# Cross-attention scores from an unscaled query in row groups, and full-height bias matmuls, in an eight-core decoder layer

## The chip, the cores and the metric

The kernel runs on 8 cores of one Trainium2 chip, the same program on each, every core with one sequence of the batch. The metric is the device time in microseconds of the slowest core. A core has five engines: TensorE (PE, with its weight loads as PEld), VectorE (DVE), ScalarE (ACT), GpSimd (POOL) and SyncE (SP), which here only issues transfers. They meet at semaphores alone.

## The reference

One decoder layer of three parts, each followed by a norm without weights. For a core x is 256 x 128 and the context 64 x 128.

```
x = norm(x + retention(x))          # 4 heads, rotary q/k of 32, v of 64, decay mask, rms norm, silu gate, @ Wo.T
q, k, v = x @ w_q.T, ctx @ w_k.T, ctx @ w_v.T          # 16 heads of 8
x = norm(x + softmax(q k.T / sqrt(8)) v @ w_o.T)
logits = x @ gate_w.T ; top 2 of the softmax over 8 experts
x = norm(x + (sum of top 2: prob * silu(x @ W_e.T + b_e)) @ combine_w.T)
norm(x) = (x - mean(x)) / sqrt(var(x) + 1e-5)
```

## The kernel before

The 256 tokens are two blocks j = 0, 1 of 128. All weights are loaded once at the start, in packs, by SP and by ACT's queue. There is no planner: each engine's instructions are written out by hand in one list (block.sync, gpsimd, scalar, vector, tensor), in the order in which they run, with a wait_ge on a named semaphore where a value or a PSUM bank is needed. An engine that waits holds everything behind it in its list. PSUM is one tensor bank[128, 8, 512], and functions such as sum1_ps(j) and max_ps(j) name its places. Where an engine would be idle, TensorE runs keep_warm(bank, n), n bf16 matmuls of zeros whose result is not read.

The order around the change, by TensorE's list. Retention ends with ret_out(1). Then come two matmuls for score_proj, which fold w_xq into the block-diagonal key key_bd (made by POOL) and give score_w, 128 rows by 16 heads x 64 keys. ScalarE copies it in two halves to fp32r (score_w_hi, the high part), and DVE (half 0) and POOL (half 1) subtract to get the low part. g_proj(1) gives the second gate; g_T(j) transposes the gated output og, residual_1(j) and ret_proj(j) add x and the projection into sum1. DVE takes stats, moments and variance of sum1, POOL raises the variance to the power -0.5 (power, L267), DVE writes the normalised x1, TensorE transposes it (x1_T) and ACT and DVE split it into a high and a low fp32r part, x1_r. Then

- x_scores(j, m): the scores of token block j by heads, one 512-column fp32r matmul for each half m of the heads; DVE takes the negated row maximum of each head (head_max, L546)
- max_T(j): the maxima transposed; ACT copies them (max_out)
- x_scores_T(n): the scores transposed, keys by tokens, for head pair n, three fp32r matmuls of 256 columns; less_max(m) subtracts the maxima by a matmul with pick; ACT takes the exponential in four pieces (L394)
- av_strips: probabilities times values for a pair of heads, 32 output rows at a time by tile_position; av_T transposes back; DVE divides by the sums (attended), att_T transposes, x_proj projects into sum2.

The second norm is made as the first. Before the experts' matmuls (upper, lower, logits: x2 and the weights in high and low fp32r parts) the expert biases are laid into their banks by biases(j), two fp32r matmuls of 64 rows and 512 columns, whose rows 0 and 32 hold the bias's high and low parts, prepared by POOL (L304, L306). The experts' weights are split by DVE (L568, L570) behind the head maxima.

L684 is the helper mm, so nearly all matmuls carry this line; they are told apart by their tiles. Transposes carry the lines of their own functions (L733 g_T, L792 x1_T, L816 max_T, L864 av_T, L868 att_T, L901 x2_T).

Of the kernel before, what the change touches and what calls it, by code (L numbers as in the profile page):

```python
# [4 lines left out]
F32 = mybir.dt.float32  # L5
F32R = mybir.dt.float32r
# [18 lines left out]
STRIPS = P // STRIP  # L25
E = 8
# [10 lines left out]
state state_kept key_proj value_proj key_kept value_kept key_masked score_proj score_hi score_whole score_lo1 score_lo2  # L37
ret_scores decayed ret_out squared rms_eps rms_rate gated scaled gT gT_kept ret_proj
stats1 moments1 var1_eps rate1 x1_kept x1T x1_hi x1_lo
x_scores max maxT maxT_kept x_scoresT exp av_early av_early_kept av_late av_late_kept av_late_kept_act av inv att attT attT_kept x_proj  # L40
# [9 lines left out]
warm_made ident_made consts_made causal_made decay_made eps_placed v_zeros v_ones out_w_scaled ffn_w_hi ffn_w_lo ident_r_made pick_made  # L50
bias_zeros bias_hi bias_lo ones_made out_stored
# [8 lines left out]
    query=(("ctxT", 2 * XK), ("w_xk", D), ("w_xq", D), ("half_mask", PAIRS)),  # L60
# [7 lines left out]
def post_ln_decoder(nc, a, out):  # L68
    ctx = ExitStack()
    with ctx:  # L70
# [19 lines left out]
        xT, ctxT, half_mask, block_mask = (part["xT_0"], part["xT_1"]), part["ctxT"], part["half_mask"], part["block_mask"]  # L90
# [6 lines left out]
        ident = sb("ident", [P, P])[:, :]  # L97
        w_ret = sb("w_ret", [P, 2, D])
        pick = sb("pick", [XH, PAIRS, 2 * XK], F32R)
        bias_in = sb("bias_in", [64, E * D])  # L100
        bias_r = sb("bias_r", [64, E * D], F32R)
        ones_r = sb("ones_r", [64, P], F32R)
# [27 lines left out]
        x1 = sb("x1", [P, J, D])  # L130
        x1_r = sb("x1_r", [D, 2, T], F32R)
# [6 lines left out]
        key_bd = sb("key_bd", [D, PAIRS, XK])  # L138
        v_bd = sb("v_bd", [P, PAIRS, STRIP])
        score_w = sb("score_w", [D, 2, XH * XK], F32R)  # L140
        score_whole = sb("score_whole_sb", [D, BANK])
        neg_max = sb("neg_max", [P, J, XH])
        maxT = sb("maxT_sb", [XH, T], F32R)
        probsT = sb("probsT", [P, PAIRS, T])
        avT = sb("avT_sb", [P, 2, J, P])
# [29 lines left out]
        QK_BANK, V_BANK, KEY_BANK, STATE_BANK, SCORE_BANK, SCORE_W_BANK, T_BANK = (6, 7), 4, 5, 6, 0, (6, 5), 4  # L175
# [3 lines left out]
        G_BANK, O_BANK, OG_T, SUM1, X1T = (5, 0), (4, 7), (4, 7), (1, 3), (4, 7)  # L179
        S_BANK = (0, 2)  # L180
        MAX_T = AV = SUM3 = (0, 2)
        SUM2 = MIX = (1, 3)
        AV_EARLY, AV_LATE = 4, (5, 6)
        Z_BANK = (4, 6)
# [13 lines left out]
        def sum1_ps(j):  # L198
            return bank[:, SUM1[j], 0:D]

        def x1T_ps(j):
            return bank[:, X1T[j], 0:P]

        def max_ps(j):
            return bank[0:XH, MAX_T[j], 256:256 + P]

# [29 lines left out]
        @block.sync  # L236
        def _(sp):
            sp.dma_start(part["x"][:, :], a["x"]).then_inc(s["x_loaded"], 16)  # L238
            sp.dma_start(part["rope"][:, :], a["rope"]).then_inc(s["rope_loaded"], 16)  # L239
            sp.dma_start(part["query"][:, :], a["query"]).then_inc(s["query_loaded"], 16)  # L240
            sp.wait_ge(s["bias_zeros"], 1)
            for row in (0, 32):
                sp.dma_start(bias_in[row:row + 1, :], a["bias"]).then_inc(s["bias_loaded"], 16)
            sp.dma_start(part["ffn"][:, :], a["ffn"]).then_inc(s["ffn_loaded"], 16)
            for j in range(J):
                sp.wait_ge(s["y_kept"], j + 1)
                sp.dma_start(out[:, j, :], y[:, j, :]).then_inc(s["out_stored"], 16)
            sp.wait_ge(s["out_stored"], 16 * J)

        @block.gpsimd  # L250
        def _(pool):
# [8 lines left out]
            pool.memset(v_bd[:, :, :], 0.0).then_inc(s["v_zeros"], 1)  # L260
            pool.memset(bias_in[:, :], 0.0).then_inc(s["bias_zeros"], 1)
            pool.memset(ones_r[:, :].bitcast(F32), 1.0).then_inc(s["ones_made"], 1)
# [6 lines left out]
            def norm_rate(k, j):  # L269
# [17 lines left out]
            pool.tensor_tensor(key_bd[:, :, :], key[:, :].unsqueeze(1).broadcast_to([D, PAIRS, XK]),  # L287
                               half_mask.unsqueeze(2).broadcast_to([D, PAIRS, XK]), ALU.mult).then_inc(s["key_masked"], 1)

            pool.wait_ge(s["consts_made"], 1)  # L290
            for j in range(J):
                power(ssq_eps[:, j, :], rms[:, j, :], s["rms_eps"], s["rms_rate"], j + 1)
            norm_rate(1, 0)
            norm_rate(1, 1)

            pool.wait_ge(s["score_hi"], 2)
            pool.wait_ge(s["score_whole"], 1)
            pool.tensor_tensor(score_w[:, 1, BANK:], score_whole[:, :], score_w[:, 0, BANK:].bitcast(F32), ALU.subtract).then_inc(s["score_lo2"], 1)  # L300

            pool.wait_ge(s["score_lo2"], 1)
            pool.wait_ge(s["bias_loaded"], 32)
            pool.tensor_copy(bias_r[:, :], bias_in[:, :]).then_inc(s["bias_hi"], 1)  # L304
            pool.wait_ge(s["bias_hi"], 1)
            pool.tensor_tensor(bias_r[32:64, :], bias_in[32:64, :], bias_r[32:64, :].bitcast(F32), ALU.subtract).then_inc(s["bias_lo"], 1)  # L306

            pool.wait_ge(s["bias_lo"], 1)
# [13 lines left out]
        def _(act):  # L322
# [37 lines left out]
            def score_w_hi(m):  # L360
                act.wait_ge(s["score_proj"], m + 1)
                act.activation(score_w[:, 0, m * BANK:(m + 1) * BANK], bank[:, SCORE_W_BANK[m], :], ACT.Copy).then_inc(s["score_hi"], 1)

            def x1_hi(j):
                act.wait_ge(s["x1T"], j + 1)
                act.activation(x1_r[:, 0, j * P:(j + 1) * P], x1T_ps(j), ACT.Copy).then_inc(s["x1_hi"], 1)
# [5 lines left out]
            score_w_hi(0)  # L372
            gate_out(1)
            g_out(0)
            score_w_hi(1)
            g_out(1)
            act.wait_ge(s["value_proj"], 1)
            act.wait_ge(s["v_zeros"], 1)
            for w in range(2):
                rows = slice(XK * w, XK * w + XK)  # L380
                act.activation(v_bd[rows, :, VW * w:VW * w + XD], value_ps[rows, :].rearrange("p (n w c) -> p n w c", w=2, c=XD)[:, :, w, :],
                               ACT.Copy).then_inc(s["value_kept"], 1)
            act.activation(score_whole[:, :], bank[:, SCORE_W_BANK[1], :], ACT.Copy).then_inc(s["score_whole"], 1)
            x1_hi(0)
            x1_hi(1)
            act.wait_ge(s["ident_made"], 2)
            act.activation(pick[:, :, :].rearrange("h n (w k) -> h (n w) k", k=XK), ident[0:XH, 0:XH].unsqueeze(2).broadcast_to([XH, XH, XK]), ACT.Copy).then_inc(s["pick_made"], 1)
            act.preload_act_table_set("exp_and_others")
            max_out(0)
            max_out(1)  # L390

            for m in range(4):
                act.wait_ge(s["x_scoresT"], m + 1)
                act.activation(probsT[:, 2 * m:2 * m + 2, :], bank[:, T_BANK + m, :].rearrange("p (n t) -> p n t", t=T), ACT.Exp).then_inc(s["exp"], 1)  # L394
            act.wait_ge(s["av_late"], 2)
            act.activation(avT[:, 1, 1, :], av_late_ps(1), ACT.Copy).then_inc(s["av_late_kept_act"], 1)
# [47 lines left out]
        def _(dve):  # L444
# [59 lines left out]
            dve.tensor_scalar(w_ret[:, :, :], w_ret_o, norm_w[:, 0:1], RV ** 0.5, ALU.mult, ALU.mult).then_inc(s["out_w_scaled"], 1)  # L504
# [18 lines left out]
            gated(0)  # L523
            sums_eps(1)
# [18 lines left out]
            def head_max(j, m):  # L543

                dve.wait_ge(s["x_scores"], 2 * j + m + 1)
                dve.tensor_reduce(neg_max[:, j, 8 * m:8 * m + 8], bank[:, S_BANK[j] + m, :].rearrange("p (n k) -> p n k", k=XK),  # L546
                                  AX.X, ALU.max, negate=True).then_inc(s["max"], 1)

            stats1(0)
            moments(1, 0)  # L550
            variance(1, 0)
            stats1(1)
            normalise(1, 0, x1[:, 0, :], sum1_ps(0), "x1_kept")
            moments(1, 1)
# [479 lines left out]
```

## Time and profile before

| | us |
|---|---|
| median of 3 runs | 47.49 (47.26 to 47.59) |
| the profiled execution | 47.55 |
| its span, slowest core (4) | 45.5 |
| spans of the other cores | 44.5 to 45.3 |
| TensorE busy | 38.3 (84%) |
| DVE, ACT, POOL busy | 26.7, 19.6, 17.0 |

The span runs from the first to the last instruction of a core; the time of the execution holds 2.05 us more around it. The 84% of TensorE hold 51 keep_warm matmuls, 14 of them before the first input is there. All times below are microseconds from the span's start on core 4.

### The profile page before, as it was taken

Reading aid. Unit: us, or ns where it says so; the run is one execution under the profiler, and the core shown is the slowest. Engines: PE = TensorE matmul, PEld = TensorE weight load, DVE = VectorE, ACT = ScalarE, POOL = GpSimd, SP = SyncE. Lnnn points to the kernel's source line nnn. Section 1 sums busy time; section 2 is a strip of 40 time slices with the busy share of each in tenths; the row PEclk is TensorE's granted clock in tenths of the full one; section 3 lists DMA queues with packets and bytes.
Section 4 is the critical chain, followed back from the end, with each engine's and each line's share of the span. In section 5 each row is a group of like instructions: output and inputs, shape, how many; then the busy total and the mean of one; then the engine's idle time right before and its main releaser. Section 6 shows DMA issues by size and latency. Waiting matters only on the chain.

```text
span 45.5 us, 782 instructions; the slowest of 8 cores (44.5 to 45.5 us)
## 1 busy us (share of the span) xinstructions
PE 38.3 (84%) x257; PEld 28.1 (62%) x257; DVE 26.7 (59%) x95; ACT 19.6 (43%) x45; POOL 17.0 (37%) x32
## 2 busy tenths in 40 slices
PE   0998949399999999999999999999979999895000
PEld 0765634169965978476997856765459889682000
DVE  0000694639537482998999933738745989917620
ACT  0029036310635928208984952078032999240000
POOL 4980790054176204399993000004400029100800
PEclk9999999999999999999999999999999999999996
DMA  0299998700000000000000000000000000000022
GB/s 0 37 299 171 190 184 257 273 30 8 0 0 0 0 14 0 0 7 0 0 0 0 0 0 0 0 0 14 0 0 0 0 0 0 0 0 0 0 58 58
DMA packets 1591, 1.82 MB, mean 40 GB/s; under 512 B 306, under 2 KB 1458, under 8 KB 1588
## 3 DMA queue, kind: packets, MB, share of 16 engines
q1 hardware_dynamic: 868, 1.12, 9.6%
q10 hardware_dynamic: 720, 0.66, 5.9%
q8 instruction: 2, 0.03, 0.3%
q14 instruction: 1, 0.01, 0.1%
HBM read 1.65 MB, written 0.13 MB: 39 GB/s over the span
## 4 chain that ended last, share of the span: by engine, by line
PE 61%; DMA 16%; DVE 6%; ACT 4%; issue 3%; SPq 2%; POOL 1%; POOLq 1%
PE bank L684 56%; DMA query_pack<-query_dram 16%; ACT h_sb L414 2%; DVE ln_stats L447 2%; DVE acc L660 2%; PE bank L864 2%; ACT diag L435 1%; POOL ln_rate L267 1%; POOLq L70 1%; PE bank L733 1%; PE bank L792 1%; PE bank L868 1%; SPq L239 1%; DVE y L463 1%; SPq L238 1%
## 5 line engine op out<-in xcount | busy, mean ns | idle before, releaser
L684 PE MATMUL bank<-warm 128*128 128x256 bf16 x51 | 8.5, 309 | 1.1 <-POOL warm L252 1.1
L267 POOL TENSOR_TENSOR ln_rate<-ln_var,minus_half 128x1 f32<-128x1 f32 x6 | 3.2, 544 | 13.6 <-DVE ln_var L458 13.5
L684 PEld LDWEIGHTS bank<-warm 128*128 128x128 bf16 x51 | 5.5, 113 | 2.7 <-POOL warm L252 1.1
L684 PE MATMUL bank<-ffn_r,x_r 128*128 128x512 f32 (+1 forms) x18 | 3.7, 353 | 0.3 <-ACT x_r L404 0.3
L471 DVE TENSOR_TENSOR by_cos<-bank,rope_pack 128x256 f32<-128x256 f32 x2 | 0.8, 422 | 5.0 <-PE bank L684 5.0
L447 DVE BATCH_NORM_STATS2 ln_stats<-bank 128x6 f32<-128x128 f32 x6 | 1.8, 297 | 3.0 <-PE bank L684 3.0
L684 PE MATMUL bank<-x_r,score_w 128*128 128x256 f32 x24 | 3.5, 292 | 0.0
L684 PEld LDWEIGHTS bank<-ffn_r,x_r 128*128 128x128 f32 x18 | 2.8, 189 | 0.9 <-ACT x_r L404 0.5
L317 POOL TENSOR_TENSOR diag<-ident,w_all 128x128 f32<-128x128 f32 x4 | 1.5, 412 | 4.9 <-DVE w_all L648 4.9
L684 PEld LDWEIGHTS bank<-x_r,score_w 128*128 128x128 f32 x24 | 3.2, 189 | 0.2
L267 POOL TENSOR_TENSOR rms<-ssq_eps,minus_half 128x4 f32<-128x4 f32 x2 | 2.2, 1080 | 2.3 <-DVE ssq_eps L509 2.3
L414 ACT ACTIVATE h_sb<-bank 128x512 f32<-128x512 f32 x4 | 2.4, 593 | 1.3 <-PE bank L684 1.2
L328 ACT ACT_TABLE_LOAD x1 | 1.3, 1283 | 3.2 <-issue 3.2
L394 ACT ACTIVATE probsT<-bank 128x512 f32<-128x512 f32 x4 | 2.2, 596 | 1.1 <-PE bank L684 1.1
L546 DVE TENSOR_REDUCE neg_max<-bank 128x8 f32<-128x512 f32 x4 | 2.6, 682 | 0.0
L306 POOL TENSOR_TENSOR bias_r<-bias_in,bias_r 32x1024 fp32r<-32x1024 f32 x1 | 2.4, 2387 | 0.1
L684 PE MATMUL bank<-diag,h_sb 128*128 128x128 f32 x16 | 2.3, 284 | 0.0
L287 POOL TENSOR_TENSOR key_bd<-key,query_pack 128x512 f32<-128x512 f32 x1 | 1.0, 1042 | 2.9 <-ACT key L355 2.9
L684 PEld LDWEIGHTS bank<-v,ret_probs 128*128 128x128 f32 x16 | 2.0, 191 | 0.2
L684 PE MATMUL bank<-v,ret_probs 128*128 128x64 f32 x16 | 2.1, 274 | 0.0
L684 PEld LDWEIGHTS bank<-diag,h_sb 128*128 128x128 f32 x16 | 2.0, 191 | 0.1
L660 DVE SCALAR_TENSOR_TENSOR acc<-h_sb,w_all,acc 128x128 f32<-128x128 f32 x6 | 2.0, 393 | 0.0
(129 smaller groups left out, 82.0 us busy)
## 6 DMA issues: line engine op xcount, KB each, us to landing
ffn_pack<-ffn_dram SPq DMA_DIRECT2D x1, 580.0 KB, 7.3
query_pack<-query_dram SPq DMA_DIRECT2D x1, 196.0 KB, 7.1
mid_pack<-mid_dram ACTq DMA_DIRECT2D x1, 132.0 KB, 6.9
out_w_pack<-out_w_dram ACTq DMA_DIRECT2D x1, 128.5 KB, 7.0
w_qk_pack<-w_qk_dram ACTq DMA_DIRECT2D x1, 128.0 KB, 3.3
x_pack<-x_dram SPq DMA_DIRECT2D x1, 128.0 KB, 3.1
w_v_pack<-w_v_dram ACTq DMA_DIRECT2D x1, 128.0 KB, 3.7
w_g_pack<-w_g_dram ACTq DMA_DIRECT2D x1, 128.0 KB, 7.3
```

The lines of the kernel that those rows point to most:

```text
L267: pool.tensor_tensor(rate, var_eps, minus_half[:, 0:var_eps.shape[-1]], ALU.pow).then_inc(done, 1)
L287: pool.tensor_tensor(key_bd[:, :, :], key[:, :].unsqueeze(1).broadcast_to([D, PAIRS, XK]), half_mask.unsqueeze(2).broadcast_to([D, PAIRS, ...
L306: pool.tensor_tensor(bias_r[32:64, :], bias_in[32:64, :], bias_r[32:64, :].bitcast(F32), ALU.subtract).then_inc(s["bias_lo"], 1)
L317: pool.tensor_tensor(diag[:, j, e, :], ident, w_all[:, j, e:e + 1].broadcast_to([P, P]), ALU.mult).then_inc(s["w_diag"], 1)
L328: act.preload_act_table_set("silu_and_others")
L394: act.activation(probsT[:, 2 * m:2 * m + 2, :], bank[:, T_BANK + m, :].rearrange("p (n t) -> p n t", t=T), ACT.Exp).then_inc(s["exp"], 1)
L414: act.activation(h[:, j, 4 * m:4 * m + 4, :], bank[:, Z_BANK[j] + m, :].rearrange("p (e d) -> p e d", d=D), ACT.Silu)\
L447: dve.bn_stats(ln[k - 1]["stats"][:, j, :], tokens).then_inc(s[f"stats{k}"], 1)
L546: dve.tensor_reduce(neg_max[:, j, 8 * m:8 * m + 8], bank[:, S_BANK[j] + m, :].rearrange("p (n k) -> p n k", k=XK), AX.X, ALU.max, negate=T ...
L660: dve.scalar_tensor_tensor(acc[:, j, n, :], h[:, j, e, :], w, acc[:, j, n - 1, :], ALU.mult, ALU.add).then_inc(mixed[j], 1)
L684: return pe.matmul(o, l, r, start=start, stop=stop, **k)
L864: return pe.transpose(av_ps(j)[:, half * P:(half + 1) * P], avT[:, half, j, :], ident)
```

## The change

Scores are no longer made from a folded weight. The query itself is projected, and from a value that the first norm has not yet scaled. Since the norm is (s - mean) times a rate per token, and the rate is positive, the maximum over keys of the unscaled scores times the rate is the maximum of the scaled ones.

- Centring is put into the weights: centre = identity - 1/128 (POOL) in the residual's matmul, and w_ret_c, the output weights less their row means (DVE sum, POOL mean and subtraction), in w_ret. So sum1 has mean 0.
- ret_proj_T(j) makes the same sum transposed, s1T. query_proj(j) multiplies it by w_xq. x_scores(j) is four fp32 matmuls of 32 rows (a group of four heads) and 256 columns, each in its own row group and bank. head_max reads them unscaled, two groups at a time.
- The rate comes in later: rate_row(j) spreads it over all rows by a matmul, ACT copies it, POOL multiplies the query (scaled_query) and s1T (scaled_x1T, for the second residual). diagonal_rate(j) is a diagonal of rates, with which max_T(j) transposes and scales the maxima in one matmul.
- x_scores_T(j, two) and less_max(j) work by row groups, 128 tokens at a time, in fp32 and fp32r; the exponentials are eight of 256 columns; av_strips(j, half) has 128 tokens.
- w_ret, pick, ScalarE's exp table load, the value copies and the split of the experts' weights change their place or their engine (the split goes from DVE to POOL).
- The bias is an fp32 matmul with all 128 rows: bias(j, m) = causal.T @ bias_in, of whose rows only row 0 holds values, 512 columns each, four in all, set between att_T and x_proj. POOL's preparation of the bias and one of its two transfers go. Of the keep_warm calls behind the first inputs two are left, of 2 and 6.

The core of the diff, TensorE's list:

```
-            pe.wait_ge(s["key_masked"], 1)
-            pe.wait_ge(s["gate_kept"], 1)
-            for m in range(2):
-                mm(bank[:, SCORE_W_BANK[m], :], w_xq[half_rows, :], key_bd[half_rows, :, :]..., tile_position=(RV * m, 0))
             pe.wait_ge(s["decayed"], 2 * RH)
             g_proj(1)
+            mm(value_ps, ctxT[:, :], w_xv).then_inc(s["value_proj"], 1)
+            residual_1(0)
             g_T(0)
+            residual_1(1)
+            keep_warm(0, 2)
+            ret_proj_T(0)
+            g_T(1)
+            ret_proj(0)
...
+            query_proj(0)
+            ret_proj(1)
+            ret_proj_T(1)
+            pe.wait_ge(s["key_masked"], 1)
+            x_scores(0)
+            rate_row(0)
+            query_proj(1)
+            pe.wait_ge(s["max"], 1)
+            rate_row(1)
+            pe.wait_ge(s["stats1"], 2)
+            x_scores(1)
+            pe.wait_ge(s["rate_rows_kept"], 2)
+            x_scores_T(0, 0)
+            max_T(0)
+            x_scores_T(0, 1)
+            less_max(0)
+            x_scores_T(1, 0)
+            max_T(1)
+            x_scores_T(1, 1)
+            av_strips(0, 0)
+            less_max(1)
+            av_strips(0, 1)
+            av_T(0, 0)
+            residual_2(0)
+            av_T(0, 1).then_inc(s["av"], 1)
+            residual_2(1)
+            av_strips(1, 0)
...
+            pe.wait_ge(s["ffn_w_lo"], 1)
+            av_strips(1, 1)
+            av_T(1, 0)
+            bias(0, 0)
             att_T(0)
+            av_T(1, 1).then_inc(s["av"], 1)
             x_proj(0)
+            bias(0, 1)
             att_T(1)
+            bias(1, 0)
             x_proj(1)
+            bias(1, 1)
+            keep_warm(AV[1], 6)
             x2_T(0)
             x2_T(1)
```

and its new functions:

```
+            def x_scores(j):
+                pe.wait_ge(s["query_kept"], j + 1)
+                for g in range(GROUPS):
+                    mm(bank[:, S_BANK[j] + g, 0:GROUP * XK], query[rows_of(g), j * P:(j + 1) * P], key_bd[rows_of(g), :, :]...,
+                       tile_position=(ROWS * g, 0)).then_inc(s["x_scores"], 1)
+            def x_scores_T(j, two):
+                pe.wait_ge(s["query_scaled"], j + 1)
+                pe.wait_ge(s["max"], 2 * j + two + 1)
+                for n in range(2):
+                    for g in (2 * two, 2 * two + 1):
+                        mm(scoresT_ps(j, g)[:, n, :], key_bd[rows_of(g), 2 * n:2 * n + 2, :]..., query_s[rows_of(g), j * P:(j + 1) * P], tile_position=(ROWS * g, 0), ...)
+            def bias(j, m):
+                mm(bank[:, Z_BANK[j] + m, :], causal[:, :], bias_in[:, m * BANK:(m + 1) * BANK], stop=False, skip_group_check=True)
```

POOL's list from the first power on: power of the rms (0), pick, power (1), norm_rate(1,0), diagonal_rate(0), norm_rate(1,1), scaled_query(0), diagonal_rate(1), scaled_query(1), scaled_x1T(0) and (1), the split of the experts' weights, norm_rate(2,0) and (2,1). The sums' scaling w_ret stands in DVE's list behind gated(0) and waits there for POOL's w_ret_c.

## Rows read from the trace of the kernel before

**Rows 1.** the chain of waits: shares by engine; a piece by start and length

```profile
PE 61%; DMA 16%; DVE 6%; ACT 4%; issue 3%; SPq 2%; POOL 1%; POOLq 1%
...
30.45 2.57 PE bank L684 x12
```

**Rows 2.** TensorE's timeline, 9 to 18 us: start, length, line, tiles, count

```profile
9.75 0.50 PE L684 MATMUL bank<-rotT_sb 32*128 32x128 f32 x8
10.18 1.10 PE L684 MATMUL bank<-v,ret_probs 128*128 128x64 f32 x8
...
12.97 1.13 PE L684 MATMUL bank<-key_bd,query_pack 64*128 64x512 f32 x4
14.04 0.70 PE L684 MATMUL bank<-w_g_pack,x_pack 128*128 128x256 f32 x2
...
17.21 0.71 PE L684 MATMUL bank<-w_ret,ogT 128*128 128x128 f32 x4
17.76 0.82 PE L684 MATMUL bank<-warm 128*128 128x256 bf16 x6
```

**Rows 3.** TensorE's timeline, 19 to 28.6 us

```profile
19.32 0.73 PE L684 MATMUL bank<-score_w,x_r 128*128 128x512 f32 x2
...
21.55 0.86 PE L684 MATMUL bank<-x_r,score_w 128*128 128x256 f32 x6
...
27.42 0.64 PE L684 MATMUL bank<-probsT,v_bd 128*32 128x128 f32 x16
28.00 0.79 PE L864 MATMUL bank<-ident,avT_sb 128*128 128x128 f32 x4
```

**Rows 4.** TensorE's timeline, 29.2 us to the experts

```profile
29.27 0.33 PE L868 MATMUL bank<-ident,att_sb 128*128 128x128 f32 x1
...
29.96 0.98 PE L684 MATMUL bank<-mid_pack,attT_sb 128*128 128x128 f32 x4
...
32.29 0.73 PE L684 MATMUL bank<-bias_r,ones_r 64*128 64x512 f32 x2
32.95 0.44 PE L901 MATMUL bank<-ident,x 128*128 128x128 f32 x2
33.65 3.72 PE L684 MATMUL bank<-ffn_r,x_r 128*128 128x512 f32 x18 [0.26 <-ACT x_r L404]
```

**Rows 5.** DVE's timeline

```profile
15.79 0.43 DVE L519 TENSOR_TENSOR og<-u,rms 128x256 f32<-128x256 f32 x1
...
21.17 1.88 DVE L546 TENSOR_REDUCE neg_max<-bank 128x8 f32<-128x512 f32 x3
...
30.49 0.30 DVE L447 BATCH_NORM_STATS2 ln_stats<-bank 128x6 f32<-128x128 f32 x1 [0.78 <-PE bank L684]
...
31.91 0.96 DVE L463 TENSOR_SCALAR x<-bank,ln_mv,ln_rate 128x128 f32<-128x128 f32 x2
```

**Rows 6.** ScalarE's timeline

```profile
21.88 1.28 ACT L388 ACT_TABLE_LOAD   x1
...
24.56 1.57 ACT L394 ACTIVATE probsT<-bank 128x512 f32<-128x512 f32 x3 [0.88 <-PE bank L684]
...
29.63 0.28 ACT L400 ACTIVATE attT_sb<-bank 128x128 f32<-128x128 f32 x1 [1.22 <-PE bank L868]
```

**Rows 7.** POOL's timeline

```profile
14.00 1.13 POOL L267 TENSOR_TENSOR rms<-ssq_eps,minus_half 128x4 f32<-128x4 f32 x1 [0.66 <-DVE ssq_eps L509]
17.02 0.55 POOL L267 TENSOR_TENSOR ln_rate<-ln_var,minus_half 128x1 f32<-128x1 f32 x1 [1.89 <-DVE ln_var L458]
...
20.80 1.03 POOL L304 CAST bias_r<-bias_in 64x1024 fp32r<-64x1024 f32 x1
21.92 2.39 POOL L306 TENSOR_TENSOR bias_r<-bias_in,bias_r 32x1024 fp32r<-32x1024 f32 x1
...
37.29 1.52 POOL L317 TENSOR_TENSOR diag<-ident,w_all 128x128 f32<-128x128 f32 x4 [4.86 <-DVE w_all L648]
```

**Rows 8.** one stretch: length, busy and count of PE, PEld, DVE, ACT, POOL, clock

```profile
4.20:9.00 4.80, 3.35 (x21) 2.11 (x21) 3.03 (x8) 1.79 (x5) 1.86 (x3) 1.00 0.82 214
```

More of the change, by code:

```diff
@@ L36 @@
 qk_proj by_cos by_sin rotated rotT rotT_kept k_decayed v_proj g_proj v_kept gate_kept
[L37 removed]
+state state_kept key_proj value_proj key_kept value_kept key_masked
 ret_scores decayed ret_out squared rms_eps rms_rate gated scaled gT gT_kept ret_proj
[L39 to L40 removed]
+centred centred_kept query query_kept stats1 moments1 var1_eps rate1 rate_diag rate_rows rate_rows_kept query_scaled x1T_made
+x_scores max maxT maxT_kept x_scoresT exp av_strips av_strips_kept av_strips_kept_act av inv att attT attT_kept x_proj
 stats2 moments2 var2_eps rate2 x2_kept x2T x2_hi x2_lo
@@ new lines, in less_max @@
+            def less_max(j):
+                pe.wait_ge(s["maxT_kept"], j + 1)
+                for n in range(2):
+                    for g in range(GROUPS):
+                        last = mm(scoresT_ps(j, g)[:, n, :], pick[rows_of(g), 2 * n:2 * n + 2, :].rearrange("p n k -> p (n k)"),
+                                  maxT[rows_of(g), j * P:(j + 1) * P], start=False, stop=n == 1, tile_position=(ROWS * g, 0), skip_group_check=True)
+                        if n == 1:
+                            last.then_inc(s["x_scoresT"], 1)
@@ L852, in _, with residual_2 @@
-            x_scores_T(7)
-            less_max(3)
-            def av_strips(o, pairs, tokens):
-                for c, n in enumerate(pairs):
-                    last = mm(o[c * STRIP:(c + 1) * STRIP, :], v_bd[:, n, :], probsT[:, n, tokens], tile_position=(0, c * STRIP))
-                return last
-            def av_T(j, half):
-                return pe.transpose(av_ps(j)[:, half * P:(half + 1) * P], avT[:, half, j, :], ident)
+            x_scores_T(1, 1)
+            def residual_2(j):
+                pe.wait_ge(s["x1T_made"], j + 1)
+                mm(sum2_ps(j), x1T[:, j * P:(j + 1) * P], ident, stop=False, skip_group_check=True)
@@ new lines, in av_strips, with av_T @@
+            def av_strips(j, half):
+                pe.wait_ge(s["exp"], GROUPS * j + 2 * half + 2)
+                for c in range(STRIPS):
+                    last = mm(av_strips_ps(j, half)[c * STRIP:(c + 1) * STRIP, :], v_bd[:, STRIPS * half + c, :],
+                              probsT[:, STRIPS * half + c, j * P:(j + 1) * P], start=j == 0, tile_position=(0, c * STRIP), skip_group_check=True)
+                last.then_inc(s["av_strips"], 1)
+            def av_T(j, half):
+                if (j, half) == (1, 1):
+                    pe.wait_ge(s["av_strips_kept_act"], 1)
+                else:
+                    pe.wait_ge(s["av_strips_kept"], 2 * j + half + 1)
+                return pe.transpose(av_ps(j)[:, half * P:(half + 1) * P], avT[:, j, half, :], ident)
```

335 lines of the change are left out of this document (159 added, 176 removed).

## The prediction

> **What bounds the kernel now.** I read the chain of waits first, then TensorE's timeline, then the other engines beside it. In the chain [rows 1] the query transfer and then TensorE hold almost everything: up to 12.97 us the changed kernel is the same, apart from off-path work, so the argument starts there. Behind it TensorE is issued nearly without a gap to 33.65, where the expert matmuls begin [rows 2 to 4]. Part of that is filler (keep_warm: 37 matmuls behind 12.97), so "TensorE is busy" does not mean "TensorE sets the end". What does: key weights (12.97), projections (to 17.76), row scores (19.32), transposed scores and maxima (21.55 to 26.26), attention output (to 28.7), x_proj, second norm, and two bias blocks, the second of which (32.29) holds x2_T back to 32.95 though x2 of block 0 is ready by 32.3 [rows 4, 5]. The expert part (33.65 to the end) keeps its instructions; I carry a shift of the 33.65 through to the end one to one.
>
> Units of cost, by start-to-start distances. A 128x128 fp32 matmul is two instructions: two matmuls take 0.55 (17.21 to 17.76), 0.28 each [rows 2]; where several follow I take 0.22, an estimate with the start-up paid once, so 0.107 an instruction. A 128x512 one has four times the columns: 4 x 0.22 = 0.86. The fp32r pair of biases before takes 0.66 (32.29 to 32.95 [rows 4]). From an fp32 matmul's start to its reader is 0.53 (29.96 to DVE at 30.49), from a transpose 0.36 (29.27 [rows 4] to 29.63 on ScalarE); ScalarE's 128x128 copy is 0.28 [rows 6]; the hop back to TensorE is 0.05.
>
> **The change, part by part.**
> Key weights. Removed are score_proj (1.07 us on TensorE, 12.97 to 14.04 [rows 2]), ScalarE's two 0.60 copies and one more, DVE's and POOL's low parts. g_proj(1) starts at 12.97, so gate(1) can start at 13.7 (0.53 and 0.2 for twice the columns behind it) and is done at 14.1, a whole 1.07 earlier. Gating then isn't the last wait: scaled(1) needs POOL's second power, 14.00 to 15.13 [rows 7]. In front of that now stand w_ret_mean (0.1 to 0.5 by the small POOL operations), w_ret_c (about 0.6, from 0.38 for 128 and twice that for 256 columns) and pick (0.3 to 0.5, a quarter of the 1.03 cast [rows 7] at least). Sums of the weights exist at 11.5, so these are done at 12.6; the first power moves 0.3 late, the second 0 to 0.2. Scaled(1) starts 15.2, before 15.79 [rows 5]: 0.5 gained of the 1.07. DVE's extra reduction (0.42) and the moved scaling (0.34) fall into its wait for squared(1) at 13.50; without that cover they would delay the second power by themselves.
>
> Projections. g_T(1) at 15.75. There are now four projection groups, the two new ones, s1T, at 0.55 each: ret_proj_T(0) 15.2, ret_proj(0) 15.97, query_proj(0) 16.52, ret_proj(1) 16.74, ret_proj_T(1) 17.29, ready 17.84. ScalarE's table load (1.28 [rows 6]) moves up to 16.6 to 17.84, ahead of centred_out(1), which its operand makes wait until 18.04 anyway. The removed 1.07 is thus nearly spent: before, ret_proj(1) ended at 17.76.
>
> Row scores. What stood between 17.76 and the first scores (19.32) was the norm's loop: stats, power 0.55, normalise, transpose, copy. Now query(0) is ready at 17.39 and x_scores(0) starts at 17.9: 1.4 early, the heart of the change. Price of four 32-row matmuls of 256 columns: the nearest row is the 32x128 one, eight instructions in 0.43 until the next work [rows 2]; fully serial they would be 0.86, fully parallel 0.21. The two 64-row matmuls at 12.97 took 1.07, serial 1.71, parallel 0.86. Both are parallel plus 0.21. So x_scores is 0.43 + 0.21 = 0.64 (bounds 0.43 and 1.71), and its reader starts 0.9 behind the start. head_max(0,0) (0.65, by 1.88 for three [rows 5]) 18.8 to 19.48; only then rate_row(1) 19.53 and x_scores(1) 19.75 to 20.4. TensorE idles about 0.6 before 19.53. POOL: power 17.85, diagonal 0.4, power until 19.35, then scaled_query(0) at 19.36 to 19.76, diagonal, scaled_query(1) by 20.7: not late.
>
> Transposed scores. x_scores_T(0,0) at 20.4, before 21.55 [rows 3]. The old stretch 21.55 to 26.26 held 24 fp32r matmuls of 256 columns (six in 0.86), 8 less_max matmuls and two transposes: 4.71 over 34, 0.14 each. New on the path: x_scores_T 0.64 or 0.43 where no other tiling precedes (two groups at a time; 0.86 if serial), max_T 0.22, ScalarE's max 0.28, less_max at 0.3 to 1.2 (eight at 0.14 are 1.1 without overlap; I take 0.5, nearest to the 32-row matmuls). By these: max_T(0) 21.05, x_scores_T(0,1) to 21.7, less_max(0) 21.8 to 22.3, x_scores_T(1,0) 22.9, max_T(1) 23.1, x_scores_T(1,1) 23.7, av_strips(0,0) 24.0 (0.29), less_max(1) 24.55. Exps of 128x256 at 0.30 apart (a 512 one is 0.60, 0.49 apart [rows 6]): last one ends at 25.7; before, the strips that read the last ones began at 27.42 [rows 3]. Then av_strips(1,0) and (1,1) to 26.4, before 28.00: 1.3 to 1.6 gained here.
> POOL has the expert weights' conversion now, taken from DVE: cast 1.04 and subtraction 1032 x 2.33 ns = 2.4 (2.39 for 1024 [rows 7]), from 21.5 to 25.0. TensorE waits for it only ahead of av_strips(1,1) at 26.1, so it costs nothing; without that 1 us of cover it costs its lateness. DVE's conversions, now gone, had ended before its next input came, so their going gives nothing.
>
> Biases. Four 128-row fp32 matmuls at 0.86 = 3.4, where there were two blocks of 0.66. They stand in TensorE's queue ahead of att_T(0), att_T(1), x_proj(1) and the rest. av_T(1,0) 26.5; bias 26.6 to 27.5; att_T(0) 27.5 (its input ready at 26.7: 0.8 late); av_T(1,1); x_proj(0) 28.17; bias to 29.25; att_T(1) 29.25; bias to 30.2; x_proj(1) 30.2, or 30.35 with 0.15 for hops that I may have missed; before, it was 30.45 [rows 1]. So nearly all that was gained is returned here. But the last bias and six fillers now run beside the norm: 30.4 to 32.0. x_proj(1) to x2(1) took 2.42 (30.45 in the chain [rows 1], to 32.87 [rows 5]); now POOL's first power is done long ahead (0.13 less): x2(1) at 32.65, x2_T(1) 32.7, experts at 32.8 instead of 33.65.
>
> **Sum.** The expert part starts 0.85 earlier. The profiled execution took 47.55 (span 45.5 and 2.05 around it); 47.55 - 0.85 = 46.7. It stands 0.06 above the median 47.49, which I neglect. Unknowns: less_max -0.4 to +1.4 for both, x_scores -0.4 to +2.1, powers and POOL's small ones +-0.2, bias exact within 0.2.
>
> **Rivals.**
> (A) Slower: changes of tiling cost more than I charge. Mechanism: TensorE empties at each change between 128-row, 32-row and 32-column work. Between x_scores(0) and av_T(1,0) there are 13 such changes, and I charge five with 0.21. If each costs 0.21, eight more are 1.7: 46.7 + 1.7 = 48.4, slower. It decides from 0.85/8 = 0.11 us a change. For it: the 0.21 beyond full overlap in both rows of [rows 2]. Against it: avT follows the 16 column strips (27.42) after 0.58, against 0.43 with four at once, so 0.15 for entering and leaving together [rows 3], and some new changes fall where TensorE waits anyway.
> The Trainium skill, "TensorEngine Tiling (Array Packing)", Key Properties, says that changing the tiling mode, not merely the tile, drains TensorE; by that rule the sum would be the 48.4 of rival A, while the trace agrees only in part: the 0.15 of the strips speaks for a cheaper switch.
> (B) The front gain is kept and biases hide: if DVE and ScalarE hops around att are slower than the bias, or less_max and x_scores reach their low bounds (-0.8), about 45.8.
> (C) POOL binds: its chain of powers, diagonals, products and conversions runs without a pause from 17.85. If its 128x128 operations are 0.2 longer each or its conversion waits on DVE, scaled_query or ffn_w_lo come 0.5 to 1 late: 47.3, no change. For: POOL's spans are rough; against: the rows agree with each other at 0.38 to 0.41.
> (D) The clock falls. The fillers go from 37 to 8, and TensorE has gaps near 19 and 25. Against: 4.2 to 9.0 had TensorE busy for 3.35 of 4.80 us with the clock granted in full [rows 8]. At half clock an attention stretch of 3.5 us becomes up to 3.5 longer: 49 or more.
> (E) The scaled-query path replaces the waits without shortening them, that is x_scores(0) waits for ret_proj_T and query copies 1 us longer than written: 47.6.
>
> **Numbers.** Forecast (gain of 0.4 to 1.3) 0.45; B 0.12; C and E 0.20; A 0.17; D 0.06. The range 45.6 to 48.4 leaves out D, half of A (0.08) and the low end of B, 0.17 in all. About 1% is what a measurement of this kernel can tell from no change. Faster by more than that (below 47.0): the forecast and B, 0.57. Within: C and E and a mild A, 0.22. Slower: the rest of A, and D, 0.21.
>
> **What would show it.** g_proj(1) follows ret_out directly; x_scores(0) near 17.9; four row-group matmuls in 0.6; x_scores_T at 20.4; last exp at 25.7; four bias matmuls of 0.86 before and behind x_proj; experts at 32.8. Wrong if the 32-row blocks each take over 0.9, if the clock leaves full speed before 41 us, or if TensorE waits on POOL.

## The result

The changed kernel takes 46.61 us (median of 10 runs, 46.37 to 46.78), the kernel before 47.45 (10 runs). The ratio is 0.9828, 95% interval [0.9794, 0.9863]: 0.84 us gained. The forecast was 46.7. The profiled execution took 46.95 with a span of 44.9, against 47.55 and 45.5.

Its chain of waits (start, length, what), cut to the pieces that matter:

```profile
1.71 7.39 DMA query_pack<-query_dram
...
18.88 0.70 DVE neg_max L592
...
27.22 0.86 PE bank L725 x2
...
29.87 0.54 POOL ln_rate L280
```

The first of these was, in the chain of the kernel before:

```profile
1.72 7.14 DMA query_pack<-query_dram
```

So the query pack landed 0.25 later on this core in the profile after. The change isn't the cause of it: the transfer is the same, and of the eight cores the first matmul on it started later on three and earlier on five. From that matmul to the end of the span the cores took 36.5 to 36.6 before and 35.7 to 35.9 after. So everything on core 4 is 0.25 late, and 0.6 of shorter span is 0.85 of gain. Below, "less 0.25" puts a time of after beside one of before. The chain has changed its kind: in [rows 1] TensorE held 61%, now 48%, with a row maximum (18.88), a bias matmul (27.22) and the norm's power on POOL (29.87) in it.

TensorE's timeline of after, to the scores (start, length, line, tiles, count):

```profile
12.29 1.00 PE L725 MATMUL bank<-v,ret_probs 128*128 128x64 f32 x8
13.13 0.65 PE L725 MATMUL bank<-w_g_pack,x_pack 128*128 128x256 f32 x2
...
18.02 0.71 PE L725 MATMUL bank<-key_bd,query 32*128 32x256 f32 x8
...
20.04 0.71 PE L725 MATMUL bank<-key_bd,query 32*128 32x256 f32 x8
20.58 0.62 PE L725 MATMUL bank<-query_s,key_bd 32*128 32x128 f32 x8
21.12 0.49 PE L725 MATMUL bank<-rate_diag,neg_max 128*128 128x128 f32 x2
21.54 0.71 PE L725 MATMUL bank<-query_s,key_bd 32*128 32x128 f32 x8
22.07 0.44 PE L725 MATMUL bank<-maxT_sb,pick 32*128 32x128 f32 x8
22.32 0.69 PE L725 MATMUL bank<-query_s,key_bd 32*128 32x128 f32 x8
22.94 0.49 PE L725 MATMUL bank<-rate_diag,neg_max 128*128 128x128 f32 x2
23.36 0.71 PE L725 MATMUL bank<-query_s,key_bd 32*128 32x128 f32 x8
24.00 0.43 PE L725 MATMUL bank<-probsT,v_bd 128*32 128x128 f32 x8
```

g_proj(1) stands right behind ret_out(1), at the place of score_proj in [rows 2]. x_scores(0) starts at 18.02, less 0.25 17.77, where the first scores of [rows 3] started at 19.32.

The row-group matmuls with query_s are x_scores_T, those with rate_diag are max_T, and those with pick are less_max.

The same from the attention's transposes to the experts:

```profile
26.89 0.33 PE L916 MATMUL bank<-ident,avT_sb 128*128 128x128 f32 x1 [0.20 <-DVE avT_sb L614]
27.06 1.02 PE L725 MATMUL bank<-bias_in,causal 128*128 128x512 f32 x2
27.92 0.27 PE L930 MATMUL bank<-ident,att_sb 128*128 128x128 f32 x1
...
28.56 0.49 PE L725 MATMUL bank<-mid_pack,attT_sb 128*128 128x128 f32 x2 [0.26 <-ACT attT_sb L440]
28.88 1.02 PE L725 MATMUL bank<-bias_in,causal 128*128 128x512 f32 x2
29.74 0.27 PE L930 MATMUL bank<-ident,att_sb 128*128 128x128 f32 x1
29.85 1.02 PE L725 MATMUL bank<-bias_in,causal 128*128 128x512 f32 x2
30.71 0.39 PE L725 MATMUL bank<-mid_pack,attT_sb 128*128 128x128 f32 x2
...
33.09 3.71 PE L725 MATMUL bank<-ffn_r,x_r 128*128 128x512 f32 x18
```

The experts start at 33.09, less 0.25 32.84, before 33.65 [rows 4]. x_proj(1), at 30.71 less 0.25 = 30.46, is where it was before, 30.45 [rows 1]. The fp32 bias matmuls (two instructions each) take 0.86 from start to start: 27.06 to 27.92, 28.88 to 29.74, 29.85 to 30.71. The granted clock was 1.00 in every stretch from 4.2 to 40.5.

### The profile page after: what moved, and what is told of

It reads as the page before. It is cut to its first block, busy times and chain, and to the rows that moved or that the text cites. A ratio compares the mean times of both kernels' runs of the same rounds, so it can differ in the third digit from the quotient of the medians.

```text
span 44.9 us, 850 instructions; the slowest of 8 cores (43.6 to 44.9 us)
## 1 busy us (share of the span) xinstructions
PE 37.1 (83%) x284; PEld 27.7 (62%) x284; DVE 23.4 (52%) x93; ACT 17.8 (40%) x46; POOL 19.3 (43%) x41
## 2 busy tenths in 40 slices
DMA packets 1589, 1.82 MB, mean 41 GB/s; under 512 B 305, under 2 KB 1457, under 8 KB 1586
## 3 DMA queue, kind: packets, MB, share of 16 engines
HBM read 1.65 MB, written 0.13 MB: 40 GB/s over the span
## 4 chain that ended last, share of the span: by engine, by line
PE 48%; DMA 16%; DVE 10%; issue 8%; ACT 5%; POOL 4%; SPq 2%; POOLq 1%
PE bank L725 44%; DMA query_pack<-query_dram 16%; POOL ln_rate L280 4%; ACT h_sb L454 2%; DVE ln_stats L487 2%; PE bank L916 2%; DVE acc L701 2%; DVE neg_max L592 2%; ACT diag L475 1%; PE bank L775 1%; POOLq L72 1%; DVE og L559 1%; DVE x L503 1%; SPq L251 1%; DVE y L503 1%
## 5 line engine op out<-in xcount | busy, mean ns | idle before, releaser
L725 PE MATMUL bank<-warm 128*128 128x256 bf16 x22 | 4.4, 366 | 1.1 <-POOL warm L263 1.1
L725 PEld LDWEIGHTS bank<-warm 128*128 128x128 bf16 x22 | 2.7, 128 | 2.4 <-POOL warm L263 1.1
L725 PE MATMUL bank<-bias_in,causal 128*128 128x512 f32 x8 | 4.0, 594 | 0.0
L419 ACT ACTIVATE probsT<-bank 128x256 f32<-128x256 f32 x8 | 2.4, 389 | 1.7 <-PE bank L725 1.7
L725 PE MATMUL bank<-query_s,key_bd 32*128 32x128 f32 x32 | 2.7, 286 | 0.0
L339 POOL TENSOR_TENSOR ffn_r<-ffn_pack,ffn_r 128x1032 fp32r<-128x1032 f32 x1 | 2.4, 2382 | 0.1
L725 PEld LDWEIGHTS bank<-query_s,key_bd 32*128 32x128 f32 x32 | 2.1, 185 | 0.4
```

Source lines behind the costliest of these rows:

```text
L339: pool.tensor_tensor(ffn_r[:, 1, :], ffn_w, ffn_r[:, 0, :].bitcast(F32), ALU.subtract).then_inc(s["ffn_w_lo"], 1)
L419: act.activation(probsT[:, 2 * g:2 * g + 2, tokens], scoresT_ps(j, g), ACT.Exp)\
L725: return pe.matmul(o, l, r, start=start, stop=stop, **k)
```

## The experiments

All times are medians; the kernel before ran beside them (47.25 to 47.57).

**1. The two halves of the change.** The kernel before with only the bias half:

```
-            keep_warm(Z_BANK[1], 5)
+            bias(0, 0)                     # fp32, 128 rows, as in the change
             att_T(0)
-            keep_warm(Z_BANK[1], 3)
-            att_T(1)
             x_proj(0)
-            x_proj(1)
-            biases(0)
-            keep_warm(Z_BANK[1], 6)
-            biases(1)
+            bias(0, 1)
+            att_T(1)
+            bias(1, 0)
+            x_proj(1)
+            bias(1, 1)
+            keep_warm(AV[1], 6)
```

> The kernel before with only the second part of the change: fp32 bias matmuls of 128 rows at the change's places between att_T and x_proj, the 14 fillers there replaced by 6 ahead of x2_T, POOL's bias preparation gone. My theory: bias matmuls of 0.86 push x_proj(1) from 30.45 to about 32.3, and x2_T no longer waits for a bias block, so the experts start at about 34.9 instead of 33.65: 48.7 us, slower by 1.2. So the front of the change alone would be worth about 2.0. Rival 1 (hidden): x_proj(1) stays and x2_T comes 0.6 early: 46.9. Rival 4, the change's gain comes from the bias part and not from the scores: at or below 46.6.

Measured 48.34 us, ratio to before 1.0186 [1.0139, 1.0234]: slower by 0.9. From there to the changed kernel it is 1.7, so the score half alone is worth twice what the whole change brings, and the bias half takes half of it back. x_proj(1) started at 32.29 in its trace, as expected, and the experts at 34.67, where 34.9 was expected.

And the changed kernel without any bias matmul:

```
-            bias(0, 0)
...
-            bias(0, 1)
...
-            bias(1, 0)
...
-            bias(1, 1)
-            upper(z_ps(0, 0), 0, half(0), False)
+            upper(z_ps(0, 0), 0, half(0), True)      # and so for the other three
```

> The changed kernel with the four bias matmuls left out, so the experts' biases are missing from the output; fillers and everything else stay. My theory: the front of the change gains about 1.3 us by the end of the attention's exponentials and the three bias matmuls ahead of x_proj(1) give most of it back. Without them att_T(0) starts at about 27.1, x_proj(1) at about 28.9 instead of 30.71, and the experts at about 31.3 instead of 33.09: 44.8 us, a gain of 1.8. Rival 1, the biases lie beside waits for DVE and ScalarE and cost little: gain under 0.4, 46.3. Rival 2, the order of waits behind x_proj matters more (POOL's powers follow each other): gain about 1.0, 45.6.

44.96 us, 0.948 [0.9428, 0.9532]: the biases cost 1.65. Its TensorE timeline, core 1:

```profile
26.76 0.33 PE L916 MATMUL bank<-ident,avT_sb 128*128 128x128 f32 x1 [0.20 <-DVE avT_sb L614]
26.96 0.33 PE L930 MATMUL bank<-ident,att_sb 128*128 128x128 f32 x1
...
28.76 0.49 PE L725 MATMUL bank<-mid_pack,attT_sb 128*128 128x128 f32 x2 [0.37 <-ACT attT_sb L440]
...
31.20 2.07 PE L725 MATMUL bank<-ffn_r,x_r 128*128 128x512 f32 x11
```

att_T(0) follows av_T(1,0) by 0.20 instead of 1.03, x_proj(1) starts 2.00 behind av_T(1,0) instead of 3.82. Both rivals fall.

**2. Which bias matmul costs.** One moved behind x_proj(1):

```
-            bias(1, 0)
             x_proj(1)
+            bias(1, 0)
             bias(1, 1)
-            keep_warm(AV[1], 6)
```

> The changed kernel with bias(1,0) moved from ahead of x_proj(1) to behind it and the six fillers dropped. My theory: one matmul of 0.86 leaves the path ahead of x_proj(1) and runs beside the second norm, whose 2.2 us from x_proj(1) to x2(1) hold 1.73 of bias matmuls: x_proj(1) at 29.85, experts at 32.3, 45.8 us. Rival 1 (biases are hidden anyway): no change, 46.6. Rival 3, the clock needs the fillers: the granted clock falls behind 30 us and it is slower than 46.6.

46.61 us, 0.981 [0.976, 0.986]: no change, and my expectation of 45.8 was wrong. Its timeline shows two reasons:

```profile
26.31 0.33 PE L916 MATMUL bank<-ident,avT_sb 128*128 128x128 f32 x1 [0.20 <-DVE avT_sb L614]
...
29.16 0.27 PE L930 MATMUL bank<-ident,att_sb 128*128 128x128 f32 x1
29.80 0.49 PE L725 MATMUL bank<-mid_pack,attT_sb 128*128 128x128 f32 x2 [0.37 <-ACT attT_sb L440]
...
31.84 0.64 PE L944 MATMUL bank<-ident,x 128*128 128x128 f32 x2
32.48 1.86 PE L725 MATMUL bank<-ffn_r,x_r 128*128 128x512 f32 x10
```

Behind att_T(1) (29.16) x_proj(1) waits 0.64 for the ScalarE copy of attT. bias(1,0) had stood in that hop; in the changed kernel the hop and the bias together are 0.97 (29.74 to 30.71), so leaving frees 0.33, not 0.86. And now two bias matmuls follow x_proj(1), so x2_T(0) goes at 31.84, and the experts wait for its copy: from av_T(1,0) to the experts it is 6.17, in the changed kernel 6.20.

So the bias matmuls ahead of att_T(j), whose input is ready, should cost (0.83 and 0.76 by the two traces), and those in the hop behind it little; with the 0.33 that is 1.9, near the 1.82 of the run without biases. All four moved by that rule, no fillers:

```
             av_T(1, 0)
-            bias(0, 0)
             att_T(0)
             av_T(1, 1)
+            bias(0, 0)
             x_proj(0)
-            bias(0, 1)
             att_T(1)
-            bias(1, 0)
+            bias(0, 1)
             x_proj(1)
+            bias(1, 0)
             bias(1, 1)
-            keep_warm(AV[1], 6)
```

> The changed kernel with its four fp32 bias matmuls in another order: bias(0,0) behind att_T(0) and av_T(1,1), bias(0,1) behind att_T(1), the other two behind x_proj(1), no fillers; the same instructions otherwise. By the run without biases the four cost 1.65 us together; by the run with bias(1,0) late that one costs nothing where it stood, since x_proj(1) waits 0.64 for DVE and ScalarE behind att_T(1). My theory now: what costs is a bias matmul ahead of att_T(j), whose input is ready (0.84 and 0.83 us late), and not one behind it, in the 0.64 hop to x_proj(j). From av_T(1,0) to the experts 5.1 us instead of 6.20: 45.5 us. Rival, any 3.4 us of bias work on TensorE cost the same wherever it stands: 46.6. Rival, without fillers the clock falls: over 46.6, and the granted clock says so.

```profile
26.25 0.33 PE L916 MATMUL bank<-ident,avT_sb 128*128 128x128 f32 x1 [0.20 <-DVE avT_sb L614]
...
26.72 1.02 PE L725 MATMUL bank<-bias_in,causal 128*128 128x512 f32 x2
27.58 0.39 PE L725 MATMUL bank<-mid_pack,attT_sb 128*128 128x128 f32 x2
...
28.77 0.38 PE L725 MATMUL bank<-mid_pack,attT_sb 128*128 128x128 f32 x2
...
31.35 3.02 PE L725 MATMUL bank<-ffn_r,x_r 128*128 128x512 f32 x15
```

45.36 us, 0.9631 [0.9593, 0.967]: 1.25 better than the changed kernel, with the same bias matmuls in another order. The six fillers are gone too, but the run before this one had none either and gained nothing. From av_T(1,0) to the experts 5.10, as expected. 3.4 us of bias work is still there; its place was most of the cost.

**3. What a change of tiling costs.** Three 128-row matmuls of zeros (bf16, 128 columns), once between row-group matmuls and once together behind max_T(1):

```
+            def plain(times):
+                for _ in range(times):
+                    mm(bank[:, 1, 384:384 + P], warm[:, :], warm[:, :], start=False, ...)
 # s1, in x_scores_T(j, two), ahead of each pass over its two groups:
+                    if j == 1 and (two, n) != (1, 0):
+                        plain(1)
 # s2:
             max_T(1)
+            plain(3)
```

> The changed kernel with three more 128-row matmuls of zeros (bf16, 128 columns), each between row-group matmuls: ahead of x_scores_T(1,0), in its middle, and in the middle of x_scores_T(1,1), so six more changes between 32-row and 128-row work, on the path. To be read against the next kernel, where the same three stand together. If a change costs 0.21 (rival A of the prediction) this is 1.3 us slower than the next; by the trace of the changed kernel (max_T takes 0.42 between row groups, where two instructions of 0.107 are 0.21) an in-and-out pair costs 0.2 and this is 0.6 slower; if changes are free, the same.

> The changed kernel with the same three matmuls of zeros right behind max_T(1), itself a 128-row matmul, so without another change of tiling. 0.06 to 0.11 each: 0.2 to 0.3 us later than the changed kernel, 46.8 to 46.9 us, whichever theory holds.

Together (s2) they cost little: 46.71 us. Apart (s1): 49.91, far beyond all expectations, because on some cores the clock fell to 0.50 behind 23 us (cores with a mean of 0.92 to 0.93 had spans of 47.6 to 48.2, those at 0.97 and above 44.8 to 45.9, a few between them 45.5 to 46.5). The price of a change is read from a core at full clock, core 4, from less_max(0) to max_T(1):

```profile
21.05 0.44 PE L725 MATMUL bank<-maxT_sb,pick 32*128 32x128 f32 x8
21.43 0.23 PE L725 MATMUL bank<-warm 128*128 128x128 bf16 x1
21.59 0.49 PE L725 MATMUL bank<-query_s,key_bd 32*128 32x128 f32 x4
22.01 0.23 PE L725 MATMUL bank<-warm 128*128 128x128 bf16 x1
...
22.59 0.49 PE L725 MATMUL bank<-rate_diag,neg_max 128*128 128x128 f32 x2
```

and the same stretch with the three together (core 2; the row of three warm matmuls):

```profile
21.67 0.44 PE L725 MATMUL bank<-maxT_sb,pick 32*128 32x128 f32 x8
...
22.54 0.49 PE L725 MATMUL bank<-rate_diag,neg_max 128*128 128x128 f32 x2
22.86 0.33 PE L725 MATMUL bank<-warm 128*128 128x128 bf16 x3
23.12 0.71 PE L725 MATMUL bank<-query_s,key_bd 32*128 32x128 f32 x8
```

From less_max(0) to max_T(1) it takes 1.54 with two splits and 0.87 without: 0.335 for each. Three together add 0.16 to the 0.42 of max_T(1) in the changed kernel (22.94 to 23.36), 0.053 each. Going from fp32 to bf16 and back is in that 0.16, so the type isn't what costs. The difference, 0.28, is one change out and one back: 0.14 each. Rival A had 0.21. The 0.14 is for changes between 32-row and 128-row work at this place; changes to and from the column strips were not tried. The Trainium skill, "TensorEngine Tiling (Array Packing)", Key Properties, says that a change of tiling mode drains TensorE; the trace agrees, with 0.14 us a change here.

Then the score matmuls in another order, meant to have one pair of changes fewer:

```
             x_scores_T(0, 0)
-            max_T(0)
             x_scores_T(0, 1)
-            less_max(0)
+            max_T(0)
             x_scores_T(1, 0)
+            less_max(0)
             max_T(1)
```

> The changed kernel with its score matmuls in another order: x_scores_T(0,1) ahead of max_T(0), x_scores_T(1,0) ahead of less_max(0). The same instructions; one in-and-out pair of tiling changes fewer. By the two runs with three matmuls of zeros one change costs 0.14 (0.33 for a matmul alone between row groups, 0.05 among its own kind). My theory: x_scores_T(1,1) ends 0.2 to 0.28 earlier: 46.35 us against 46.6. Rival: less_max(0) comes 0.4 later, so ScalarE's first four exponentials do (22.9 instead of 22.5), and if they are the bound the gain is lost: 46.6 to 46.8.

46.29 us, 0.9779 [0.9736, 0.9822], against 0.9828 for the changed kernel: 0.2 to 0.3 less, though the two intervals overlap. But the expectation counted wrongly. In both orders max_T(0) and max_T(1) each stand between 32-row matmuls, which makes four changes either way, so this run says nothing of the price of one. Its trace shows another gain (core 2):

```profile
21.13 0.74 PE L725 MATMUL bank<-query_s,key_bd 32*128 32x128 f32 x16
21.80 0.49 PE L725 MATMUL bank<-rate_diag,neg_max 128*128 128x128 f32 x2
...
24.18 0.43 PE L725 MATMUL bank<-probsT,v_bd 128*32 128x128 f32 x8
```

x_scores_T(0,0) works in row groups 0 and 1, x_scores_T(0,1) in 2 and 3. In the changed kernel, with max_T(0) between them, they took 0.54 and 0.53 (20.58 to 21.12, 21.54 to 22.07); one right behind the other they take 0.67. That is under the 0.86 of 16 instructions of 0.107 two at a time, so the two halves overlap. From x_scores_T(0,0) to av_strips(0,0), with as many changes, it is 3.05 (21.13 to 24.18) instead of 3.42 (20.58 to 24.00).

**4. The old bias form, and the clock.** The changed kernel with fp32r biases (64 rows, both parts prepared by POOL behind the experts' weights), all behind x_proj(1):

```
-            bias(0, 0) ... bias(0, 1) ... bias(1, 0)
             x_proj(1)
-            bias(1, 1)
-            keep_warm(AV[1], 6)
+            for j in range(J):
+                for m in range(2):
+                    bias(j, m)             # ones_r, bias_r
+            keep_warm(AV[1], 3)
```

> The changed kernel with the biases as the kernel before makes them (fp32r, 64 rows, high and low part prepared by POOL, here behind the split of the experts' weights, 25.2 to 28.8 us) and all four behind x_proj(1), then three fillers. The output is complete. My theory: the same path as with no bias at all, since 4 x 0.33 = 1.3 us fits beside the norm: x_proj(1) at 28.9, experts at 31.3, 44.8 us. If POOL's preparation (3.4 us) delays the norm's first power, var(0) ready at about 28.9, it costs 0 to 0.5: 44.8 to 45.3. Rival 1: no change, 46.6.

Median 48.33 us. Cores at full clock had spans of 41.9 to 43.1 (one 44.0), as expected; up to six of eight in one execution fell to half clock for a time (means 0.89 to 0.91) and had 44.5 to 46.6. Core 1, length of the stretch, busy time (and count) of PE, PEld, DVE, ACT, POOL, then the clock:

```profile
25.00:29.00 4.00, 3.18 (x29) 2.01 (x30) 2.20 (x10) 2.00 (x6) 3.38 (x3) 1.00 0.00 0
29.00:33.00 4.00, 3.85 (x13) 2.38 (x12) 1.59 (x8) 0.94 (x3) 0.55 (x2) 0.50 0.02 4
```

Then the same kernel with eleven fillers in TensorE's waits:

```
+            keep_warm(0, 2)
             av_T(1, 0)
             att_T(0)
             av_T(1, 1)
+            keep_warm(0, 3)
             x_proj(0)
             att_T(1)
+            keep_warm(0, 4)
             x_proj(1)
...
             x2_T(0)
+            keep_warm(AV[1], 2)
             x2_T(1)
```

> The kernel with fp32r biases behind x_proj(1), with eleven more fillers (2 ahead of av_T(1,0), 3 ahead of x_proj(0), 4 ahead of x_proj(1), 2 between the two x2_T) in places where TensorE waited anyway. In the run without them some cores held the full clock and had spans of 42.1 to 43.1 us, others fell to half from about 29 us on and had 44.5 to 46.5. My theory: the clock fell because of TensorE's idle time between 25 and 29 us; with it filled all cores hold the full clock: spans 42 to 43, 44.9 us. Rival, the clock falls for another reason (the fp32r matmuls of 64 rows, the chip): cores at 0.89 as before, 46.8 to 48.6 us.

```profile
25.00:29.00 4.00, 4.00 (x40) 2.63 (x38) 2.03 (x10) 2.01 (x7) 3.39 (x3) 1.00 0.02 4
29.00:33.00 4.00, 4.00 (x23) 2.99 (x24) 2.84 (x17) 1.89 (x4) 0.83 (x2) 1.00 0.00 0
```

44.94 us, 0.9523 [0.9491, 0.9555], with a mean clock of 0.968 or more on every core. The fillers cure it here. But that TensorE's idle time from 25 to 29 caused it is not shown: the run without biases had the same busy time there and less behind it, and kept the clock, on every core of every execution:

```profile
25.00:29.00 4.00, 3.18 (x34) 2.06 (x31) 2.21 (x10) 2.01 (x8) 0.14 (x2) 1.00 0.01 4
29.00:33.00 4.00, 3.12 (x21) 2.47 (x21) 2.67 (x16) 2.06 (x4) 1.04 (x2) 1.00 0.00 0
```

What differs on TensorE behind 28.8 is four fp32r matmuls of 64 rows and three bf16 ones against six bf16 ones. The next run has those four in a row too.

The kernel before, its two bias blocks together:

```
             biases(0)
-            keep_warm(Z_BANK[1], 6)
             biases(1)
```

> The kernel before, with its two fp32r bias blocks one behind the other and the six fillers between them dropped. The prediction said that the second block (32.29 to 32.95) held back x2_T of both token blocks. Theory: x2_T(0) at 32.3 and x2_T(1) at 32.9, the moment x2(1) is ready; the experts start at 33.05 instead of 33.65: 46.9 us against 47.45. Then two thirds of the change's gain could be had without the new scores. Rival: x2_T isn't the bound, no change. Rival: without the fillers the clock falls, slower.

Five of six executions (46.88 to 49.02, median 48.83) had one or two cores whose clock fell behind 32 us (mean 0.92 to 0.95, spans to 47.1); the other cores had 43.6 to 44.9, against 44.5 to 45.5 with the blocks apart, and the one execution without a fall took 46.88. So the prediction's reading of [rows 4], that the second block held x2_T back, holds: 0.6 lay there. It can't be had by this edit alone: with the six fillers gone the clock fell. In the runs on the biases neither their form nor the missing fillers was enough by itself: fp32r biases with the fillers around them kept the clock (the kernel before, and the one with eleven more), and so did fp32 biases without any filler (experiment 2); it fell where four fp32r matmuls stood in a row with few fillers or none. Why the two together do it stays open.

**5. POOL's cover.** The experts' weights split on DVE again, ahead of its copy of max_T(1) (four lines moved from POOL's list to DVE's).

> The changed kernel with the split of the experts' weights back on DVE, behind the head maxima and ahead of the copy of max_T(1). Theory: nothing waits for POOL's split (ends 25.24, TensorE asks at 26.2), and DVE has it done by about 24.1 (0.6 to 1.1 for the cast, 1.24 for the subtraction, from 22.2): the copy of max_T(1) comes 0.6 late, at 24.1, where less_max(1) starts at 24.35: no change, 46.6. If the cast takes 1.9 as in the kernel before, the copy comes at 25.3 and costs 1.0: 47.6. Rival C of the prediction (POOL's chain binds): faster than 46.6.

46.53 us, 0.9843 [0.9788, 0.9899]: no change, so neither does the split bind on POOL nor does its place on DVE. The powers and products, the rest of POOL's chain, stayed where they were; for them the changed kernel's timeline speaks, where x_scores_T(0,0) (20.58) follows x_scores(1) without a gap. DVE's row:

```profile
21.49 0.69 DVE L605 CAST ffn_r<-ffn_pack 128x1032 fp32r<-128x1032 f32 x1
```

The cast took 0.69. In the kernel before, with POOL busy beside it, it took 1.90:

```profile
22.96 1.90 DVE L568 CAST ffn_r<-ffn_pack 128x1032 fp32r<-128x1032 f32 x1
```

That one ended 0.55 behind POOL's bias subtraction of 21.92 to 24.31 [rows 7], as if it had waited for it. The Trainium skill, "SBUF — State Buffer", "SBUF: two separate sides", says that a DVE operation in a two-port mode or with two SBUF inputs and a GpSimd operation take their shared port pair exclusively, each for a whole instruction; the two rows agree with that, if the cast ran in such a mode, which no row here shows.

**6. A version that beats both.** The reordering of 3 on the filled kernel of 4.

> The same reordering on top of the kernel with the late fp32r biases and fillers (44.94 us). Theory: 0.2 to 0.28 less, 44.7 us. If ScalarE's exponentials are the bound: 44.9 to 45.1.

44.53 us (44.26 to 44.85, 6 runs), 0.9402 [0.9352, 0.9453]: 2.9 under the kernel before, with a mean clock of 0.967 or more on every core. Against the filled kernel (0.9523 [0.9491, 0.9555]) it is 0.4 less, more than the 0.2 to 0.28 expected, and here the two intervals are apart. Its trace has the gain of 3 again: 3.05 from x_scores_T(0,0) to av_strips(0,0), 3.41 in the filled kernel.

## Why the prediction was right, and where it missed

It forecast 46.7 and its likeliest case happened. Its starts, against measured ones less 0.25:

| | predicted | measured |
|---|---|---|
| x_scores(0) | 17.9 | 17.77 |
| head_max(0,0) | 18.8 | 18.63 |
| x_scores(1) | 19.75 | 19.79 |
| x_scores_T(0,0) | 20.4 | 20.33 |
| less_max(0) | 21.8 | 21.82 |
| av_strips(0,0) | 23.7 | 23.75 |
| last exponential ends | 25.7 | 25.78 |
| av_T(1,0) | 26.5 | 26.64 |
| x_proj(1) | 30.2 to 30.35 | 30.46 |
| experts | 32.8 | 32.84 |

- Key weights and projections: right. scaled(1) waits for POOL's power, at 15.41 less 0.25, so half of score_proj's 1.07 was lost, as forecast.
- Row scores: x_scores 0.65 and 0.54 for a forecast of 0.64. The reading that row groups run at once holds: 1.71 if serial.
- Tiling changes: mis-sized. The sum charged five at 0.21, 1.05. There are 13. If the 0.14 of experiment 3 holds for all, which was not measured, they are 1.8, less where a wait covers one, and up to 0.8 was missed.
- less_max: mis-sized the other way. 0.5 was taken; the first took 0.25 (22.07 to 22.32), the second, between column strips, 0.38, of which a change is part. So the sum had some 0.4 too much for the two together. The upper bound (1.1 to 1.2 each) was far off.
- These two errors cancel by about half, and that was luck. What is left fits the trace roughly: from x_scores(0) to av_T(1,0) the forecast had 8.6 and the trace has 8.87.
- Biases: right in size (0.86 each) and in effect: nearly all of the front's gain was given back. The prediction wrote down that bias(0,0) makes att_T(0) 0.8 late though its input is ready. What it didn't see is that their order, not their amount, did most of that: bias(0,0) and bias(0,1) ahead of a ready att_T cost 0.8 each, bias(1,0) in the hop 0.33.
- The 0.85 itself: x_proj(1) came where it was before, so it was won behind it, where the second bias block had held x2_T back (0.6 by experiment 4, the kernel before with its blocks together) and where the norm took 2.2 instead of 2.42 from x_proj(1) to x2(1).
- POOL: TensorE didn't wait for it in the scores, and relieving it of the split changed nothing (experiment 5). Rival C fell. So did B (the biases weren't hidden, they cost 1.65) and E (x_scores(0) came at 17.77).
- Rival A had the mechanism right and the price half too high (0.21 for 0.14). By its own reckoning anything over 0.11 should have taken the whole gain, and 0.14 is over it. That reckoning left the five charged changes at 0.21 and less_max at 0.5; with those at their measured sizes the 13 changes cost 0.4 more than the sum had, not 0.85, so A did not decide. Rival D, the clock, got 0.06 on the ground that 4.2 to 9.0 was only 70% busy at full clock [rows 8]. The changed kernel kept the clock, but three variants close to it or to the kernel before didn't, with TensorE busier than that. The argument was weak, and the risk larger.

## What to carry to other kernels

Filler work in a queue isn't free because it is off the chain by size: put it behind the instruction that starts a round trip over other engines, and never ahead of one whose input is ready. Here the same 3.4 us cost 1.65 or 0.4 us by their order. When small matmuls in row or column groups are mixed with full ones, count the changes between them in both orders before crediting a new order with fewer, group them by kind, and put matmuls of different row groups side by side. And when keep-warm matmuls go, look at the clock of every core, not only at the median of one.

## What was not expected of the hardware

- A change between 32-row and 128-row matmuls cost 0.14 us; eight fp32 instructions of 32 rows x 256 columns in four groups take 0.54 where serial work would be 1.71. Two blocks of eight on different row groups took 0.67 one behind the other and 1.07 with other work between them.
- fp32r matmuls in row groups were very cheap: eight of 32 rows x 128 columns in 0.25.
- With six more tiling changes the clock fell from full to half on some cores near 23 us, while the trace shows TensorE busy for 2.00 of 2.00 us just before (core 3, 21 to 23 us). Core 4 of the same profile had the same 2.00 of 2.00 and kept the clock, so busy time in the trace did not tell the two apart.
- A DVE cast of 1032 columns took 0.69 with POOL idle (experiment 5) and, in the kernel before, 1.90 beside a POOL operation.
